# Graph network on one core: nineteen places gathered instead of sixteen, by the last edges in static spans

## The chip, the cores and the metric

One core of a Trainium2 chip. The metric is the time on the device in microseconds, from the first to the last instruction of one launch. TensorE multiplies matrices (PE in the profile; PEld is its loading of the stationary operand), VectorE is DVE, ScalarE is ACT, GpSimd is POOL, and SyncE (SP) only issues DMAs.

## The reference, cut to what matters

```python
# 3125 nodes x 128 features; 103125 edges sorted by target (50000 both ways, and one loop per node)
deg = max(number of edges into each node, 1); deg_isqrt = deg ** -0.5
h = relu(layernorm(x))
feat = h
for i in range(10):                                   # ten hops
    agg = segment_sum(feat[src] * (deg_isqrt[dst] * deg_isqrt[src])[:, None], dst)
    feat = layer_reg[i] * (agg * 0.9 + 0.1 * h) + (1 - layer_reg[i]) * feat
x = x + feat
emb = relu(layernorm(x))
for _ in range(4):                                    # four message steps
    m = (emb @ W_msg.T + b_msg).reshape(n, 4, 128)    # a message per node and edge type
    r = segment_sum(m[src, edge_type], dst)
    emb = gru_cell(r, emb, w_ih, w_hh, b_ih, b_hh)
x = x + emb
```

## The kernel before

Node n is at place n // 25 (0 to 124, a partition) and in tile n % 25. The program has three stages.

**Counting (up to about 405 us).** The edges, in 825 chunks of 125, are turned into a matrix of counts: how many edges of each type lead from which node to which node. For each target place, GpSimd copies a window of chunks, VectorE marks places and nodes with comparisons (L1218, L1220), ScalarE and VectorE weigh the marks, and TensorE counts by matmuls (L793). For every block of eight places, ScalarE takes the counts out of PSUM and parts them into bytes (L603, L614, `part_lane`), in two buffers by turns; SP stores each block to HBM (L373, in SP's own DMA queue, behind the loads of the edges, of the chunk bounds and of x), and ScalarE, before it writes a buffer again, waits until the block two before is stored. VectorE adds the digits for the hops (`sum_digits`, L1244 to L1248). At the end of this stage a flag is made; if anything did not fit, the whole kernel takes a general path instead.

**Ten hops (to about 1108 us).** 25 tile sums a hop, each of 25 matmuls with 256 columns (L1016); VectorE makes new features of each (L1427 to L1448) and feeds TensorE's next hop. Beside three of the last hops it does small preparations, tile by tile: `scales_beside`, `edges_beside` (15 operations on the edges to be gathered) and `targets_beside` (eight markings, L1617).

**Four message steps (from about 1108 us).** TensorE makes messages, 25 tiles (L875); VectorE adds the bias and splits them in two halves of f16 (L1688, L1681), with ScalarE between (L686). SP stores them to HBM in five pieces (`STORED`, L417). For the places 0 to 108 ("dense"), the sums over edges are matmuls of messages against counts, which VectorE unpacks from bytes type by type (`unpack`, L1519): seven blocks of four or three tiles (436 or 327 columns), per block four types x 25 tiles x 2 halves (L912). Pass (k, t) is block k, type t, 50 matmuls. In block 0, passes 0 and 1 are woven into the making of the messages. For the places 109 to 124 ("picked"), GpSimd gathers the message of each edge by indirect DMAs of 125 rows (L508), 120 a step in 24 lots of five, into four shelves by turns; it starts when all messages are stored. TensorE adds a lot with ten matmuls of 50 columns (L926) against marks of the targets, after the passes that `LOTS_AT` lists, the last after (5, 2). A shelf is filled again when its lot is used.

Each block and the picked places are a turn: ScalarE (L694) and VectorE (L1702) scale and split the sums, TensorE makes 18 products for the gates (L895), and both engines update the embedding (L699 to L721 and L1708 to L1721). `ORDER` puts the picked turn between the dense blocks 5 and 6. The gates of block k-1 follow pass (k, 0), those of the picked turn follow (6, 1), and the first two messages of the next step follow (6, 2); they need the whole picked turn. Today the sums of the picked turn are taken together with those of dense block 5, before the update of block 5.

## Time and profile before

| | |
|---|---|
| median of 3 runs | 2251.32 us (2249.81 to 2252.12) |
| profiled execution | 2250.78 us, span of instructions 2248.9 us |
| busy: TensorE, VectorE, ScalarE, GpSimd | 2064.0, 1346.0, 495.3, 885.8 us |
| dense matmuls (L912) | 5600, 960.8 us busy |
| gathers (L508) | 480, 616.6 us busy |
| matmuls of picked rows (L926) | 960, 36.6 us busy |

The span is the time from the first to the last instruction, 1.9 us less than the execution's own time. A duration of a matmul holds the fill and drain of the array and overlaps with its neighbours, so prices are taken from the distance of starts.

### The profile page before, as it was taken

The page shows a single profiled execution, that of the slowest core. Times are in us where ns is not written, and L with a number is a line of the kernel's source. Part 1 is how long each engine was busy: PE and PEld are TensorE (multiplying, and loading weights), DVE is VectorE, ACT ScalarE, POOL GpSimd, SP SyncE. Part 2 cuts the span into 40 slices and gives each one's busy share as a digit, 9 for nine tenths or more (in the row PEclk, how much of TensorE's full clock was granted, in tenths as well). Part 3 has the DMA queues.
Part 4 walks back from the last instruction along what each step waited for, and adds up shares of the span by engine and source line. Part 5 has one row for each costly group of instructions (what it writes and reads, how often), then busy time and mean ns, then how long its engine had stood idle before and what let it go on. Part 6 is the DMA issues. An engine that isn't in the chain of part 4 may idle for free.

```text
span 2248.9 us, 42235 instructions
## 1 busy us (share of the span) xinstructions
PE 2064.0 (92%) x15410; PEld 1443.1 (64%) x16017; DVE 1346.0 (60%) x2875; ACT 495.3 (22%) x1130; POOL 885.8 (39%) x1022
## 2 busy tenths in 40 slices
PE   3666665899999999999899999999999999999998
PEld 2333333899989988898655576555765557655576
DVE  8999998777777778786842236422354223553233
ACT  4989887200000000000210002100022000220001
POOL 4978773000000000000058860488604886048870
PEclk9555555899999999999999999999999999999999
DMA  2000000000000000002431111311103111033111
GB/s 83 24 35 35 24 35 36 30 1 2 1 2 2 2 1 2 1 1 91 145 93 42 42 34 40 99 41 42 36 23 113 41 43 37 24 112 70 41 39 31
DMA packets 62730, 89.73 MB, mean 40 GB/s; under 512 B 31953, under 2 KB 48927, under 8 KB 59654
## 3 DMA queue, kind: packets, MB, share of 16 engines
q1 hardware_dynamic: 21185, 54.88, 7.4%
q0 software_dynamic: 38400, 31.28, 6.0%
q8 instruction: 121, 1.98, 0.4%
q10 hardware_dynamic: 2944, 0.93, 0.2%
q14 instruction: 80, 0.66, 0.1%
HBM read 47.48 MB, written 39.05 MB: 38 GB/s over the span
## 4 chain that ended last, share of the span: by engine, by line
PE 75%; DVE 16%; issue 4%; DVEq 3%; ACT 2%; POOL 0%; POOLq 0%; DMA 0%; ACTq 0%
PE ps L912 39%; PE ps L1016 28%; PE ps L895 4%; DVE marks L1218 3%; DVEq L1205 2%; DVE m_full L1688 2%; DVE m_parts L1681 2%; DVE weighed L1223 1%; PE ps L926 1%; DVE dig L1246 1%; DVE big L1248 1%; PE ps L875 1%; PE ps L837 1%; PE ps L1001 1%; DVE hot_pair L1220 1%
## 5 line engine op out<-in xcount | busy, mean ns | idle before, releaser
L508 POOL DMA_INDIRECT big<-messages_by_edge_kind,edge_row x480 | 616.6, 1285 | 1156.7 <-issue 876.2
L912 PE MATMUL ps<-slots,m_parts 125*128 125x436 fp8e4 (+1 forms) x5600 | 960.8, 330 | 4.5 <-DVE m_parts L1681 3.2
L912 PEld LDWEIGHTS ps<-slots,m_parts 125*128 125x128 f16 x5600 | 539.9, 98 | 360.6
L1016 PE MATMUL ps<-parts,big 125*128 125x256 f16 x6125 | 669.0, 273 | 1.1 <-DVEq L1630 1.1
L1016 PEld LDWEIGHTS ps<-parts,big 125*128 125x128 fp8e4 x6125 | 590.7, 98 | 64.1
L1519 DVE TENSOR_SCALAR slots<-big 128x1400 int32<-128x1400 int32 (+1 forms) x224 | 196.5, 920 | 259.5 <-PE ps L912 241.3
L793 PE MATMUL ps<-hot_pair,weighed 125*128 125x228 f16 x1000 | 219.5, 372 | 118.4 <-ACT weighed L621 73.1
L793 PEld LDWEIGHTS ps<-hot_pair,weighed 125*128 125x128 f16 x1000 | 118.0, 124 | 219.8 <-ACT weighed L621 181.3
L621 ACT ACTIVATE weighed<-marks,win_w 125x128 f16<-125x128 f16 x625 | 194.5, 390 | 40.7 <-DVE marks L1218 40.7
L560 ACT ACTIVATE rs<-rs 125x25 f32<-125x25 f32 (+3 forms) x5 | 1.1, 216 | 697.5 <-DVE rs L1088 697.5
L1708 DVE SCALAR_TENSOR_TENSOR gate_r<-ps,over,gate_r 128x436 f32<-128x436 f32 (+2 forms) x32 | 20.0, 624 | 213.6 <-PE ps L895 169.6
L1220 DVE TENSOR_TENSOR hot_pair<-iota_pair,win_key 125x1824 f16<-125x1824 f16 x125 | 137.6, 1101 | 0.0
L694 ACT ACTIVATE r_parts<-ps,over 128x436 f16<-128x436 f32 (+2 forms) x32 | 18.3, 586 | 532.5 <-PE ps L912 493.2
L1446 DVE SCALAR_TENSOR_TENSOR hop_tmp<-ps,coef,g 125x128 f32<-125x128 f32 x250 | 87.3, 349 | 79.8 <-PE ps L1016 76.6
L1702 DVE SCALAR_TENSOR_TENSOR r_parts<-ps,over,r_parts 128x436 f16<-128x436 f32 (+2 forms) x32 | 19.7, 625 | 191.4 <-ACT r_parts L694 106.1
L462 POOL COPY win_place<-tab 125x16 f16 x125 | 70.3, 563 | 80.4 <-PE ps L793 52.5
L1218 DVE TENSOR_TENSOR marks<-iota_row,win_place 125x1024 f16<-125x1024 f16 x125 | 85.8, 686 | 15.0 <-PE ps L793 10.3
L1448 DVE SCALAR_TENSOR_TENSOR hop_tmp<-ps,coef,hop_tmp 125x128 f32<-125x128 f32 x250 | 87.7, 351 | 8.8
L875 PE MATMUL ps<-w_parts,emb_parts 128*125 128x512 f16 x300 | 81.3, 384 | 9.0 <-DVE m_full L1688 9.0
L1427 DVE TENSOR_SCALAR parts<-hop_tmp,scale 125x128 f16<-125x128 f32 x225 | 64.4, 286 | 36.2 <-DVE hop_tmp L1448 26.9
L1441 DVE SCALAR_TENSOR_TENSOR g<-hd,anchor,hop_tmp 125x128 f32<-125x128 f32 x225 | 79.0, 351 | 9.7 <-DVE hop_tmp L1440 1.5
L686 ACT ACTIVATE m_parts<-m_full 125x512 f16<-125x512 f32 x100 | 62.5, 630 | 99.5 <-DVE m_full L1688 85.0
(231 smaller groups left out, 1553.2 us busy)
## 6 DMA issues: line engine op xcount, KB each, us to landing
messages_by_edge_kind<-m_parts SPq DMA_DIRECT2D x20, 1120.0 KB
packed_counts<-packed SPq DMA_DIRECT2D x16, 625.0 KB, 2.9
big<-messages_by_edge_kind,edge_row POOLq DMA_INDIRECT x480
big<-packed_counts SPq DMA_DIRECT2D x4, 1400.0 KB, 6.4
big<-packed_counts SPq DMA_DIRECT2D x3, 1050.0 KB, 5.8
messages_by_edge_kind<-m_parts SPq DMA_DIRECT2D x20, 130.0 KB
hd<-in_x SPq DMA_DIRECT2D x1, 1562.5 KB
x_again<-in_x SPq DMA_DIRECT2D x1, 1562.5 KB
```

The lines of the kernel that those rows point to most:

```text
L508: pool.indirect_dma_start(out=picked[0:CH, r, w, :, :].rearrange("p h f -> p (h f)"), out_offset=None, in_=m_dram[:, :], in_offset=bass.In ...
L621: act.activation(weighed[0:CH, b, w, :], marks[0:CH, b, w, :], ACT.Copy, scale=win_w[0:CH, v, w:w + 1]).then_inc(s_weighed, 1)
L793: last = pe.matmul(ps[:, j, 0:KP], weighed[0:CH, b, w, :], hot_pair[0:CH, b, w, :], start=w == 0, stop=w == W - 1, skip_group_check=True)
L875: last = pe.matmul(ps[0:Q, 6 + a % 2, :], emb_parts[:, h, a, :], w_parts[:, w, :], start=n == 0, stop=n == 2)
L895: last = pe.matmul(out, g_parts[:, w, j * F:(j + 1) * F], value(h), start=start and m == 0, stop=stop and m == 2)
L912: last = pe.matmul(ps[:, k % 2, 0:SIZES[k] * QD], m_parts[0:Q, a, t, h, :], slots_f8[0:Q, t % 2, 0:SIZES[k], a, 0:QD], start=a == 0 and t ...
L1016: last = pe.matmul(ps[:, n % RING, 0:2 * F], tot_f8[0:Q, c, a, :], both((parts0, parts1)[par], a), start=a == 0, stop=a == TILES - 1)
L1218: TT(by_two(marks[0:CH, b, :, :], 128), row(iota_row[0:CH, :], W, 128), each(win_place[0:CH, v, :, :], W, 128), ALU.is_equal).then_inc(s_m ...
L1220: TT(by_two(hot_pair[0:CH, b, :, :], KP), row(iota_pair[0:CH, :], W, KP), each(win_key[0:CH, v, :, :], W, KP), ALU.is_equal).then_inc(s_pa ...
L1446: step(STT(out=hop_tmp[0:Q, 0, :], in0=bank[:, 0:F], scalar=column(coef, c), in1=tile_of(g, c), op0=ALU.mult, op1=ALU.add))
L1448: step(STT(out=hop_tmp[0:Q, 1, :], in0=bank[:, F:2 * F], scalar=column(coef, c), in1=hop_tmp[0:Q, 0, :], op0=ALU.mult, op1=ALU.add))
L1519: last = TS(slots[:, t % 2, a:z].bitcast(I32).rearrange("p (n b w) -> p n b w", b=NBD, w=2), big1[:, first:first + size * TILE_D].bitcast( ...
```

## The change

It moves three places, 106 to 108, from the dense to the picked part (`QD` 109 to 106), so that a dense block has 424 or 318 columns and the picked turn 475 instead of 400. The gathered edges are now simply the last 16,640 edges, 130 gathers of 128 rows a step in 26 lots, whatever node they lead to; those that lead to earlier places get no mark. Each gather marks targets in a static span of 40 nodes (`BASES`), so the matmuls have 40 columns, and since spans overlap, one matmul with zeros clears the whole bank first. The last two lots come after pass (6, 0). SP loads the targets, sources and types of these edges directly, one edge to a partition, so every element of 4 bytes stands alone; these three loads come in SP's queue right behind the load of x. VectorE works out rows and marks from them in nine operations (`late_edges`) ahead of the last two `sum_digits`, and marks in seven pieces beside one hop; the staging on GpSimd and `edges_beside` are gone. ScalarE and VectorE take the picked sums after the update of dense block 5 instead of before it. The messages are stored in six pieces, the last one of two tiles. The diff, cut to its core:

```diff
@@ -44,25 +44,30 @@
 EMB_BANK = [5, 6, 7, 0, 1, 2, 3]
 OUT_BANK = [6, 7, 1, 6, 7, 1, 0]
 ROWS_A = 112
-QD = 109
+QD = 106
 NBD = (QD + BQ - 1) // BQ
 QS = NBD * BQ
 TILE_D = TILES * QS
-GW = 15
-PC = 2 * TILES
-PAIRS = (Q - QD) // 2
+GE = 128
+GATHERS = 130
+FIRST_EDGE = E - GATHERS * GE
+PC = 40
+PICKED = TILES * (Q - QD)
+BASE_STEP = 5
+BASE_ROWS = (GATHERS + BASE_STEP - 1) // BASE_STEP
+BASE_AT = PICKED - (250 * GATHERS - 125) // 66 - PC // 2
+BASES = [min(max(BASE_AT + 19 * (j // BASE_STEP) + 4 * (j % BASE_STEP), 0), PICKED - PC) for j in range(GATHERS)]
+MARKED = 21
 ORDER = [("dense", 0), ("dense", 1), ("dense", 2), ("dense", 3), ("dense", 4), ("dense", 5), ("picked", 0), ("dense", 6)]
 TURNS = len(ORDER)
 TURN_OF = {what: u for u, what in enumerate(ORDER)}
 LOT = 5
-LOTS = PAIRS * GW // LOT
+LOTS = (GATHERS + LOT - 1) // LOT
+LOT_SIZE = [min(LOT, GATHERS - LOT * lot) for lot in range(LOTS)]
 SHELVES = 4
-USES = LOTS // SHELVES
-LOTS_AT = {(1, 0): (0, 1), (1, 1): (2,), (1, 2): (3,), (1, 3): (4, 5), (2, 0): (6,), (2, 1): (7,), (2, 2): (8, 9), (2, 3): (10,),
-           (3, 0): (11, 12), (3, 1): (13,), (3, 2): (14,), (3, 3): (15,), (4, 0): (16, 17), (4, 1): (18,), (4, 3): (19, 20),
-           (5, 0): (21,), (5, 1): (22,), (5, 2): (23,)}
+LOTS_AT = {(1, 0): (0, 1), (1, 1): (2, 3), (1, 2): (4,), (1, 3): (5,), (2, 0): (6, 7), (2, 1): (8,), (2, 2): (9,), (2, 3): (10,), (3, 0): (11, 12), (3, 1): (13,), (3, 2): (14,), (3, 3): (15,), (4, 0): (16, 17), (4, 1): (18,), (4, 2): (19,), (5, 0): (20, 21), (5, 1): (22,), (5, 2): (23,), (6, 0): (24, 25)}
 RING_AT = (TILES * TILE_D + 63) // 64 * 64
-STORED = [(0, 5), (5, 10), (10, 15), (15, 20), (20, 25)]
+STORED = [(0, 5), (5, 10), (10, 15), (15, 20), (20, 23), (23, 25)]
@@ -368,6 +376,10 @@
             sp.dma_start(hd[0:Q, :, :].rearrange("p c f -> p (c f)"), x_v).then_inc(s_x, 16)
+            with nc.allow_non_contiguous_dma("last edges, one to a partition"):
+                for to, a in ((late_target, dst), (edge_row, src), (late_type, edge_type)):
+                    sp.dma_start(to[0:GE, :], a[FIRST_EDGE:E].rearrange("(j p) -> p j", p=GE)).then_inc(s_late, 16)
             for blk in range(NB):
...
@@ -501,13 +506,13 @@
                 for s in range(STEPS):
                     pool.wait_ge(s_mst, 16 * 2 * len(STORED) * (s + 1))
                     for lot in range(LOTS):
-                        r = lot % SHELVES
-                        pool.wait_ge(s_got_used[r], USES * s + lot // SHELVES + 1)
-                        for w in range(LOT):
+                        turn, r = divmod(LOTS * s + lot, SHELVES)
+                        pool.wait_ge(s_got_used[r], turn + 1)
+                        for w in range(LOT_SIZE[lot]):
                             at = lot * LOT + w
                             pool.indirect_dma_start(
-                                out=picked[0:CH, r, w, :, :].rearrange("p h f -> p (h f)"), out_offset=None, in_=m_dram[:, :],
-                                in_offset=bass.IndirectOffsetOnAxis(ap=edge_row[0:CH, at:at + 1], axis=0)).then_inc(s_got[r], 16)
+                                out=picked[0:GE, r, w, :, :].rearrange("p h f -> p (h f)"), out_offset=None, in_=m_dram[:, :],
+                                in_offset=bass.IndirectOffsetOnAxis(ap=edge_row[0:GE, at:at + 1], axis=0)).then_inc(s_got[r], 16)
...
@@ -709,9 +714,10 @@
                     if what == "dense":
                         act.wait_ge(s_slot_free, TYPES * (BLOCKS * s + i + 1) + 2)
                         sum_high(ps[:, i % 2, 0:SIZES[i] * QD], r_parts[:, u % 2, 0, 0:SIZES[i] * QD])
-                    if u + 1 < TURNS and ORDER[u + 1][0] == "picked":
-                        act.wait_ge(s_got_used[SHELVES - 1], USES * s + USES + 1)
-                        sum_high(picked_sums(0), picked_parts(0, u + 1, 0))
+                    else:
+                        turn, r = divmod(LOTS * (s + 1) - 1, SHELVES)
+                        act.wait_ge(s_got_used[r], turn + 2)
+                        sum_high(picked_sums(0), picked_parts(0, u, 0))
...
@@ -919,12 +926,15 @@
             def picked_rows(s, lot):
-                r, (pair, first) = lot % SHELVES, divmod(lot * LOT, GW)
-                wait_alone(s_got[r], 16 * LOT * (USES * s + lot // SHELVES + 1))
-                for w in range(LOT):
+                turn, r = divmod(LOTS * s + lot, SHELVES)
+                wait_alone(s_got[r], 16 * shelf_rows(LOTS * s + lot))
+                if lot == 0:
+                    pe.matmul(ps[:, 6, 0:PICKED], zeros[0:GE, :], hot_room[0:GE, 0:PICKED].bitcast(F8), start=True, stop=False, skip_group_check=True)
+                for w in range(LOT_SIZE[lot]):
+                    at = lot * LOT + w
                     for h in range(2):
-                        last = pe.matmul(ps[:, 6, pair * PC:(pair + 1) * PC], picked[0:CH, r, w, h, :], hot_to_f8[0:CH, pair, first + w, :],
-                                         start=first + w == 0 and h == 0, stop=first + w == GW - 1 and h == 1, skip_group_check=True)
+                        last = pe.matmul(ps[:, 6, BASES[at]:BASES[at] + PC], picked[0:GE, r, w, h, :], hot_to_f8[0:GE, at, :],
+                                         start=False, stop=at == GATHERS - 1 and h == 1, skip_group_check=True)
                 last.then_inc(s_got_used[r], 1)
             def gnn_step(s, more_steps):
...
+            def late_edges():
+                at = slice(0, GATHERS)
+                rel, base, low = late_rel[0:GE, at], late_base[0:GE, at], late_low[0:GE, at]
+                target, kind, within, row = late_target[0:GE, :], late_type[0:GE, :], win_to[0:GE, :], edge_row[0:GE, :]
+                dve.wait_ge(s_late, 48)
+                step(TS(base, base, 0.0, float(PICKED - PC), ALU.max, ALU.min))
+                step(TS(rel, target, -float(TILES * QD), None, ALU.add))
+                step(TT(within, rel, base, ALU.subtract))
+                step(TS(low, within, 0.0, None, ALU.is_lt))
+                step(STT(out=low, in0=rel, scalar=0.0, in1=low, op0=ALU.is_ge, op1=ALU.mult))
+                step(STT(out=low, in0=within, scalar=PC - 0.5, in1=low, op0=ALU.is_gt, op1=ALU.add))
+                step(dve.tensor_reduce(over1[0:GE, 2:3], low, AX.X, ALU.add))
+                step(TS(over1[0:GE, 2:3], over1[0:GE, 2:3], -4.0, None, ALU.mult))
+                STT(out=row, in0=row, scalar=float(TYPES), in1=kind, op0=ALU.mult, op1=ALU.add).then_inc(s_rows, 1)
             def onehots_general(n, q, b, m):
@@ -1291,6 +1311,7 @@
                 block_of(blk, blk % 2)
             for q in range(BQ * (NB - 1), Q):
                 onehots(q, q % DEPTH, q % WINDOWS)
+            late_edges()
             sum_digits(NB - 2, 0)
             sum_digits(NB - 1, 1)
...
-            def mark_targets(pair):
-                at = win_to[0:CH, pair * GW:(pair + 1) * GW]
-                TT(hot_to[0:CH, pair, :, :], iota_to[0:CH, :].rearrange("p (o n) -> p o n", o=1).broadcast_to([CH, GW, PC]),
-                   at.rearrange("p (m o) -> p m o", o=1).broadcast_to([CH, GW, PC]), ALU.is_equal).then_inc(s_sel, 1)
+            def mark_targets(piece):
+                a, z = piece * MARKED, min((piece + 1) * MARKED, GATHERS)
+                TT(hot_to[0:GE, a:z, :], iota_to[0:GE, :].rearrange("p (o n) -> p o n", o=1).broadcast_to([GE, z - a, PC]),
+                   win_to[0:GE, a:z].rearrange("p (m o) -> p m o", o=1).broadcast_to([GE, z - a, PC]), ALU.is_equal).then_inc(s_sel, 1)
...
-                def edges_beside(c):
-                    pieces = edge_parts()
-                    if c in range(3, 3 + len(pieces)):
-                        pieces[c - 3]()
                 def targets_beside(c):
-                    if c in range(2, 2 + 2 * PAIRS, 2):
-                        mark_targets(c // 2 - 1)
+                    if c % 3 == 2 and c // 3 * MARKED < GATHERS:
+                        mark_targets(c // 3)
                 with dve.Fori(0, HOPS // 2 - 2) as i:
...
-                for h, beside in ((HOPS - 4, scales_beside), (HOPS - 3, edges_beside), (HOPS - 2, targets_beside)):
+                for h, beside in ((HOPS - 4, scales_beside), (HOPS - 3, targets_beside), (HOPS - 2, None)):
...
@@ -1757,8 +1740,6 @@
                             add_results((0, 1, 2))
                         sum_low(turn, ps[:, i % 2, 0:n], r_parts[:, u % 2, 1, 0:n], r_parts[:, u % 2, 0, 0:n])
                         if not last:
-                            if after[0] == "picked":
-                                sum_low(turn + 1, picked_sums(after[1]), picked_parts(after[1], u + 1, 1), picked_parts(after[1], u + 1, 0))
                             unpack(s, i + 1, 1)
                             meanwhile = lambda: unpack(s, i + 1, 2)
                         elif more_steps:
@@ -1771,6 +1752,8 @@
                     update(step, turn, n, emb[:, tiles, places],
                            lambda m: m[:, 0:n].rearrange("p (c q) -> p c q", q=places.stop - places.start), meanwhile)
                     dve.sem_inc(s_emb, 1)
+                    if after and after[0] == "picked":
+                        sum_low(turn + 1, picked_sums(after[1]), picked_parts(after[1], u + 1, 1), picked_parts(after[1], u + 1, 0))
                     if what == "dense" and not last:
                         unpack(s, i + 1, 3)
                     if more_steps:
```

In parts not shown, the waits count 26 lots of up to five gathers, the flag also sums what falls outside a span (one more matmul), and GpSimd makes the spans' bases and the zeros at the start.

## Rows read from the trace of the kernel before

**Rows 1.** The page, first part: busy us, share of the span, instructions.
```profile
PE 2064.0 (92%) x15410; PEld 1443.1 (64%) x16017; DVE 1346.0 (60%) x2875; ACT 495.3 (22%) x1130; POOL 885.8 (39%) x1022
```

**Rows 2.** Busy us by stretch: length, then each engine (instructions), TensorE clock, DMA share, GB/s.
```profile
41.00:380.00 339.00, 219.89 (x1001) 118.14 (x1001) 319.61 (x455) 305.78 (x799) 259.62 (x508) 0.58 0.07 29
405.00:1108.00 703.00, 695.06 (x6300) 621.50 (x6607) 534.44 (x1641) 17.10 (x48) 0.38 (x1) 0.99 0.06 19
1145.00:2249.00 1104.00, 1086.96 (x7267) 657.74 (x7538) 408.00 (x589) 141.19 (x228) 616.62 (x480) 1.00 0.19 50
```

**Rows 3.** Groups by form, TensorE: count, busy us, mean ns, idle before.
```profile
L912 PE MATMUL ps<-slots,m_parts 125*128 125x436 fp8e4 x3200 | 616.9, 350 | 4.5 <-DVE m_parts L1681 3.2 <-DVE slots L1519 1.3
...
L912 PE MATMUL ps<-slots,m_parts 125*128 125x327 fp8e4 x2400 | 343.8, 304 | 0.0
```

**Rows 4.** TensorE in order of time: start us, us, instruction.
```profile
1169.02 0.73 PE L895 MATMUL ps<-emb_parts,g_parts 128*128 128x436 f16 x3
...
1172.36 0.70 PE L926 MATMUL ps<-hot_to,big 125*128 125x50 fp8e4 x20
1172.92 9.47 PE L912 MATMUL ps<-slots,m_parts 125*128 125x436 fp8e4 x50
1182.23 0.42 PE L926 MATMUL ps<-hot_to,big 125*128 125x50 fp8e4 x10
1182.50 9.47 PE L912 MATMUL ps<-slots,m_parts 125*128 125x436 fp8e4 x50
...
1296.73 7.17 PE L912 MATMUL ps<-slots,m_parts 125*128 125x327 fp8e4 x50
1303.74 0.41 PE L926 MATMUL ps<-hot_to,big 125*128 125x50 fp8e4 x10
```

**Rows 5.** VectorE, and TensorE after it, while messages are made, in order of time.
```profile
1397.98 0.69 DVE L1688 SCALAR_TENSOR_TENSOR m_full<-ps,bias_msg 125x512 f32<-125x512 f32 x1
...
1420.59 0.69 DVE L1688 SCALAR_TENSOR_TENSOR m_full<-ps,bias_msg 125x512 f32<-125x512 f32 x1
...
1425.14 28.05 PE L912 MATMUL ps<-slots,m_parts 125*128 125x436 fp8e4 x150 [0.34 <-DVE slots L1519]
```

**Rows 6.** TensorE at a step's end, in order of time.
```profile
1366.50 0.74 PE L895 MATMUL ps<-emb_parts,g_parts 128*128 128x400 f16 x3
1367.08 0.67 PE L895 MATMUL ps<-r_parts,g_parts 128*128 128x400 f16 x3
1367.59 0.74 PE L895 MATMUL ps<-emb_parts,g_parts 128*128 128x400 f16 x3
...
1376.76 1.46 PE L875 MATMUL ps<-w_parts,emb_parts 128*125 128x512 f16 x6
```

**Rows 7.** VectorE at the counting's end and in a hop, in order of time.
```profile
374.04 0.81 DVE L1244 TENSOR_SCALAR dig<-packed 128x1250 int32<-128x1250 int32 x1 [5.03 <-ACT packed L614]
...
901.96 0.21 DVE L1588 TENSOR_SCALAR hot_to<-hot_to 125x120 int32<-125x120 int32 x1
```

**Rows 8.** GpSimd's gathers of one step, the first and last of 120.
```profile
1428.82 1.21 POOL L508 DMA_INDIRECT big<-messages_by_edge_kind,edge_row  x1 [92.58 <-DMA messages_by_edge_kind<-m_parts]
...
1617.51 1.21 POOL L508 DMA_INDIRECT big<-messages_by_edge_kind,edge_row  x1 [0.30 <-issue]
```

**Rows 9.** DMA from 16.5 to 17 us; the packed stores (KB, us to landing); ScalarE at 106.
```profile
q10 hardware_dynamic: 333, 0.00, 37.9%
...
packed_counts<-packed SPq DMA_DIRECT2D x16, 625.0 KB, 2.9
...
106.15 1.71 ACT L614 ACTIVATE packed<-words 128x1800 uint8<-128x1800 uint8 x1
```

**Rows 10.** VectorE and ScalarE around the picked turn, in order of time.
```profile
1363.54 0.50 DVE L1717 TENSOR_TENSOR hd<-cand,gate_r 128x327 f32<-128x327 f32 x1
1364.13 0.48 ACT L690 ACTIVATE emb_parts<-hd 128x327 f16<-128x327 f32 x1 [2.55 <-DVEq L1773]
...
1374.65 0.58 DVE L1721 SCALAR_TENSOR_TENSOR emb_parts<-hd,emb_parts 128x400 f16<-128x400 f32 x1 [0.68 <-ACT emb_parts L690]
```

75 lines of the change are left out of this document (20 added, 55 removed).

## The prediction, made blind

> **What bounds the kernel now.** I read the page's busy shares first, then the busy time by stretch, because one share over a program with three stages hides its limits. TensorE is busy 92% of the span [rows 1]. By stretch it is 65% busy at a clock of 0.58 while the edges are counted (41 to 380 us), where VectorE has 94%; 99% busy in the ten hops; and 98% busy at full clock in the four message steps from 1145 us on [rows 2]. So in the steps a microsecond taken from TensorE is a microsecond of the span, unless another engine paces that place; in the counting it is not. Grouping the instructions by form then shows where those 1,104 us go: 5,600 dense matmuls, 3,200 with 436 moving columns and 2,400 with 327 [rows 3]. Their recorded durations overlap, so I take their price from the order in time: 50 of 436 columns start at 1172.92 and the next group starts at 1182.23, 186.2 ns each; 50 of 327 columns take 7.01 us, 140.2 ns each [rows 4]. The slope is 46.0/109 = 0.422 ns a column.
>
> **The dense part.** Nineteen places are gathered where sixteen were, so a dense block is 4 x 106 = 424 columns wide where it was 436, or 318 where it was 327. Each step has 800 matmuls of the first kind and 600 of the second: 800 x 12 x 0.422 = 4.05 us and 600 x 9 x 0.422 = 2.28 us, 6.33 us a step. Not all of it is a gain. While the messages of a step are made, VectorE runs without a pause at 1.413 us a tile (16 tiles from 1397.98 to 1420.59), and TensorE's first matmul after it waited for VectorE's slots [rows 5]. TensorE's savings in the first two passes of block 0 (100 matmuls x 5.07 ns = 0.51 us) become waiting there. That leaves 5.82 us a step, 23.3 us in all.
>
> **The gates.** Each dense turn has 18 gate products, four turns with 12 columns fewer and three with 9: 75 x 18 x 0.422 = 0.57 us saved a step, 0.07 of it behind VectorE at the step's end. The picked turn grows from 400 to 475 columns. Three products on the embedding take 0.58 us and three on the sums 0.51 us, start to start [rows 6], that is 193 and 170 ns; the first reads 25 short runs, and I add 75 x 0.422 = 32 ns to each of the 18: 0.57 us. Net 0.07 us lost a step, 0.3 us in all.
>
> **The picked rows.** Ten of today's matmuls of 50 columns take 0.27 us and twenty 0.56 us [rows 4], 27.5 ns each with their wait. There will be 260 a step where there are 240, with 40 columns each. No row has 40. If a column is worth 0.422 ns also here, one takes 23.3 ns and the step's 6.06 us replace 6.60; if something other than the columns holds them at 27.5 ns, it is 7.15 us. So -0.54 or +0.55 us a step, equally near the one row there is; I take 0 and keep both ends, plus or minus 2.2 us. The new matmul that clears the bank has 475 columns, 0.20 us a step, 0.8 us in all.
>
> **Work that I cost at nothing.** On VectorE the nine preparing operations on 130 elements come at the end of the counting, just ahead of a place where it stood idle for 5.03 us until ScalarE had packed its bytes; a like operation on 120 elements took 0.21 us [rows 7], and with the gap of a chain that is some 0.26 to 0.31 us. Nine are 2.3 to 2.8 us, and fit; without that idle they would cost all of it. Fifteen such operations leave the hops and eight markings become seven of 840 elements, one tile in three: VectorE is 76% busy there beside a TensorE at 99% [rows 2], and catches up in between. GpSimd's staging of pairs goes; what followed it there waited for the degrees anyway. VectorE's start has three tiny operations fewer (at 0.2 us each, 0 to 0.6 us gained; I take 0.3), the flag one matmul more (0.1 us lost).
>
> **The gathers.** GpSimd issues 120 a step, without a pause, the first at 1428.82 and the last at 1617.51: 1.586 us apart [rows 8]. For 130 the last is issued at 1633.4 and, with 2.9 us from issue to landing as the small packed stores have [rows 9], there at 1636.3. When does TensorE want it? From 1425.14 on, 14 passes of 9.06 us, 9 of 6.82, gates of 4 x 3.25 and 2 x 2.45 (today 3.34 between 1169.02 and 1172.36, [rows 4]) and 24 lots of 0.27 give 1637.9: 1.6 us of slack. The last store of messages, now two tiles instead of five, lets GpSimd begin up to 2 us sooner. So no wait, but a thin margin.
>
> **The picked turn's sums, now later.** ScalarE and VectorE sum it up only after the update of dense block 5, which ends at 1364.04; ScalarE's copy ends at 1364.61 [rows 10]. With some 0.65 us for each of the two sums (0.50 us for 327 columns and 0.58 for 400 give 1.1 ns a column) and 0.1 us of gaps, the sums are there at 1366.0. TensorE wants them at 1366.9: pass (6,1) began 7.01 us before the gates of 1366.50 [rows 6], and lots and a shorter pass make it 1359.49 + 0.56 + 6.82. That is 0.9 us to spare. What is late next: the picked embedding, finished at 1375.23 [rows 10] and wanted at 1376.76 [rows 6]. It moves by 0.38 (later gates) + 0.38 (12 wider products) + 9 x 0.08 (wider operations) to 1376.7, the demand to 1377.5. Hidden too, by 0.8 us.
>
> **The sum:** -23.3 + 0.3 + 0.8 - 0.3 + 0.1 = -22.4 us. Against the profiled execution, 2250.78 us (span 2248.9), that is 2228.4; its time is within 0.6 us of the median of 2251.32, and I say 2228.7.
>
> **Rivals.** (1) *The edge loads hold up the counting.* SP's three new loads bring 3 x 16,640 single elements of 4 bytes, in the queue ahead of the sixteen packed stores. ScalarE packs block 2 at 106.15 [rows 9], into a buffer that the store of block 0 must have left: the loads must be through by about 103 us. In the half microsecond from 16.5 on, the bias loads moved 333 packets in 37.9% of 16 engines [rows 9], 9.1 ns of an engine each: 49,920 x 9.1 / 16 = 28 us, and as they begin behind the load of x (I estimate between 12 and 30 us), done by 59 us at the latest. At the rate of that row itself, 666 a microsecond, 75 us, done between 87 and 105. In time, or just so. But no row shows such a stream sustained. From about 600 a microsecond down it is late; at 200, 250 us of loading put off the counting by about 150 us, near 2375 us. It decides whether this ends slower: a rate under 450 (gain eaten up, about 20 us late). For it: the number of packets, and that everything in the queue waits behind them. Against: both rates. The Trainium skill has a rule against this edit (DMA: Bandwidth & Descriptors, Rules for kernel authors): a strided last dimension becomes one descriptor per element. By it the count of 49,920 stands, and the time is the one above; the trace agrees in so far as the bias loads appear as hundreds of packets. A second form of this rival is at the start: ScalarE asks for its biases just after SP's loads are issued, and should they have to wait until one to three of the loads are made up, at the above rates 9.5 to 25 us each, VectorE would begin to count that much later less some 5 us: up to 2299 us. The issues of the bias loads are short whatever they carry, which speaks against it. The Trainium skill describes such a sharing (Perfetto Trace Analysis, DMA Instruction, HWDGE: the issuing engines share one descriptor generator and lock it); no row here shows it at work. (2) *The gathers run late.* If 128 rows cost 128/125 of 125 rows, the last one is 5 us later, and TensorE waits 1.4 to 3.4 us a step; with the sums of the picked turn late by as much as half a microsecond too, 6 to 16 us are given back: 2235 to 2245 us. For it: slacks of 0.8 to 1.6 us. Against: the pace of the issues looks fixed, 1.21 us in nearly all. (3) *The change does not do what it says:* a node outside its static span would set the flag and send the kernel down its general path, many times slower. Worked out from the inputs, all targets lie 0 to 39 within their spans of 40, and place 106 begins at chunk 698, above the 692 that is asked for. Under 1%.
>
> **How the numbers follow.** The forecast case has 0.71 (2224 to 2234 us: the bounds of the picked matmuls, 2.2 us, and as much again for the gaps that I took over), the late gathers or sums 0.13, the edge loads 0.15 (0.03 of it ending within 0.2% of today, 0.12 above), the flag the rest. What a measurement of this kernel can tell from no change is about 0.2%, 4.5 us; faster by more is 0.71 + 0.13, 0.84 in all, same 0.03, slower 0.13. The range 2223 to 2243 holds the first case and most of the second; the likeliest one's own is 2224 to 2234.
>
> **What would show it.** Right: 50 matmuls of 424 columns in 9.06 us and of 318 in 6.82; no wait of TensorE on the picked rows, on the sums of the picked turn or on the embedding at the step's end; four steps of 5 to 6 us less each; the counting ending where it ended. Wrong: packed stores that land late or ScalarE idle near 106 us; a start of the counting after 41 us; a wait of TensorE's weight load ahead of lots 20 to 25; picked matmuls at 27.5 ns.

## The result: slower by 7.9%, and where the time went

The changed kernel takes 2428.27 us (median of 4 runs, 2423.9 to 2436.79) against 2251.49 us: ratio 1.079, 95% interval 1.076 to 1.082. Forecast were 2228.7 us and a range of 2223 to 2243. Its profiled execution took 2436.79 us, with a span of 2435.1.

From the page of the kernel after: TensorE's busy time, its clock in 40 slices, and the DMA queues (packets, MB, share).

```profile
PE 2123.7 (87%) x15496; PEld 1465.9 (60%) x16111; DVE 1337.5 (55%) x2865; ACT 495.3 (20%) x1130; POOL 794.9 (33%) x1040
...
PEclk9555556999999999999899898999998998999989
...
q0 software_dynamic: 16640, 34.11, 5.4%
```

TensorE is busy for longer than before with less work [rows 1]. Queue q0 carries the gathers: 16,640 packets for 520 gathers, 32 each; in the page of before they were 38,400 for 480, 80 each. The last digits of the clock row fall below 9 again and again, where it stood at full clock before. The counting and the hops did not move: messages begin at 1108.98 us (1108.55 before). All of the loss is in the four steps, which the stretch from 1145 us on shows:

```profile
1145.00:2435.00 1290.00, 1148.10 (x7352) 680.74 (x7632) 400.86 (x589) 141.33 (x228) 522.34 (x519) 0.92 0.16 45
```

1290 us, against 1104 [rows 2], with 0.92 of the full clock instead of 1.00. The groups of TensorE and GpSimd in the kernel after (count, busy us, mean ns, idle before and what ended it) name the new kind of idle time:

```profile
L919 PE MATMUL ps<-slots,m_parts 125*128 125x424 fp8e4 (+1 forms) x5600 | 1005.9, 337 | 70.1 <-issue 64.7 <-DVE m_parts L1664 3.2 <-DVE slots L1539 1.5
...
L882 PE MATMUL ps<-w_parts,emb_parts 128*125 128x512 f16 x300 | 84.7, 397 | 22.5 <-DVE m_full L1671 22.5
...
L936 PE MATMUL ps<-hot_to,big 128*128 128x40 fp8e4 x1040 | 47.2, 182 | 45.0 <-issue 45.0
```

```profile
L513 POOL DMA_INDIRECT big<-messages_by_edge_kind,edge_row x520 | 523.8, 1007 | 1442.8 <-issue 881.0 <-DMA messages_by_edge_kind<-m_parts 290.0 <-PE ps L936 271.8
```

64.7 + 45.0 = 109.7 us of TensorE's idle time ended with "issue": the profile shows no engine and no transfer that released it. Below, such time is called idle without a releaser. Such a place, in order of time (TensorE, then GpSimd, then the stretch with its clock, 0.70; the last group is cut off by the window's end at 1173 us):

```profile
1141.55 20.96 PE L919 MATMUL ps<-slots,m_parts 125*128 125x424 fp8e4 x116 [0.39 <-DVE slots L1539]
1163.21 0.70 PE L919 MATMUL ps<-slots,m_parts 125*128 125x424 fp8e4 x3 [0.71 <-issue]
1164.64 0.34 PE L919 MATMUL ps<-slots,m_parts 125*128 125x424 fp8e4 x1 [0.73 <-issue]
1166.04 0.53 PE L919 MATMUL ps<-slots,m_parts 125*128 125x424 fp8e4 x2 [1.07 <-issue]
...
1171.64 1.57 PE L919 MATMUL ps<-slots,m_parts 125*128 125x424 fp8e4 x4 [0.89 <-issue]
```

```profile
1143.27 1.29 POOL L513 DMA_INDIRECT big<-messages_by_edge_kind,edge_row  x1 [738.38 <-issue]
1144.87 0.94 POOL L513 DMA_INDIRECT big<-messages_by_edge_kind,edge_row  x1 [0.30 <-issue]
...
1167.81 0.94 POOL L513 DMA_INDIRECT big<-messages_by_edge_kind,edge_row  x1 [0.30 <-issue]
```

```profile
1163.00:1172.00 9.00, 3.83 (x12) 1.00 (x12) 0.00 (x0) 0.31 (x1) 4.53 (x5) 0.70 0.16 44
```

Until 1162.5 us the matmuls run at 179 ns each, all inputs being there. Then they come one to three at a time, 1.4 us apart, until 1171.64. GpSimd's gathers are new there too: 0.94 us and a gap of 0.30 us, where each took 1.21 us before [rows 8]. The first twenty run from 1143.27 to 1167.81; the stall begins at the fifteenth and ends 3.8 us after the last one's start. So it goes in every step. Runs of five gathers back to back do no harm; in the runs of 10 to 20 the stalls begin at the 8th to 15th gather and end 2 to 4 us after the last one's start. Beside passes of 424 columns (a matmul each 0.18 us) they begin at the 12th to 15th, beside those of 318 (0.135 us) at the 8th to 11th. After a stall the clock is at its lower level (1.2 GHz) for a while: the granted share is 0.50 from 1204 to 1214.3 us, and the 50 matmuls from 1211.12 on take 10.5 us instead of 9.0.

Not only TensorE's matmuls are late. ScalarE takes the sums of dense block 0 when the 100th of the matmuls from 1141.55 on is done, which ends at 1159.6 us, before the first gap. Here it starts 12.0 us after that, when the stall is over; with 125 rows and ten instructions (a version below) the same matmul ends at 1160.03 and ScalarE starts 0.04 us after it:

```profile
1171.69 0.61 ACT L699 ACTIVATE r_parts<-ps,over 128x424 f16<-128x424 f32 x1 [33.32 <-remote]
```

```profile
1160.07 0.61 ACT L700 ACTIVATE r_parts<-ps,over 128x424 f16<-128x424 f32 x1 [21.31 <-PE ps L920]
```

### The profile page after: what moved, and what is told of

It is laid out like the page before. It is cut to its first block, busy times and chain, and to the rows that moved or that the text cites. A ratio compares the mean times of both kernels' runs of the same rounds, so it can differ in the third digit from the quotient of the medians.

```text
span 2435.1 us, 42381 instructions
## 1 busy us (share of the span) xinstructions
PE 2123.7 (87%) x15496; PEld 1465.9 (60%) x16111; DVE 1337.5 (55%) x2865; ACT 495.3 (20%) x1130; POOL 794.9 (33%) x1040
## 3 DMA queue, kind: packets, MB, share of 16 engines
q0 software_dynamic: 16640, 34.11, 5.4%
## 4 chain that ended last, share of the span: by engine, by line
PE 71%; DVE 15%; issue 9%; ACT 2%; DVEq 2%; POOLq 0%; POOL 0%; DMA 0%; ACTq 0%
PE ps L919 37%; PE ps L1026 26%; PE ps L902 4%; DVE marks L1222 2%; DVE m_full L1671 2%; DVEq L1209 2%; DVE m_parts L1664 2%; PE ps L936 1%; DVE weighed L1227 1%; DVE dig L1250 1%; DVE big L1252 1%; ACT weighed L626 1%; PE ps L843 1%; PE ps L882 1%; PE ps L1011 1%
## 5 line engine op out<-in xcount | busy, mean ns | idle before, releaser
L919 PE MATMUL ps<-slots,m_parts 125*128 125x424 fp8e4 (+1 forms) x5600 | 1005.9, 337 | 70.1 <-issue 64.7
L513 POOL DMA_INDIRECT big<-messages_by_edge_kind,edge_row x520 | 523.8, 1007 | 1442.8 <-issue 881.0
L919 PEld LDWEIGHTS ps<-slots,m_parts 125*128 125x128 f16 x5600 | 554.6, 101 | 456.2 <-issue 140.8
L1539 DVE TENSOR_SCALAR slots<-big 128x1400 int32<-128x1400 int32 (+1 forms) x224 | 189.2, 888 | 372.6 <-remote 192.6
L699 ACT ACTIVATE r_parts<-ps,over 128x424 f16<-128x424 f32 (+2 forms) x32 | 18.7, 584 | 720.5 <-PE ps L919 585.2
L1685 DVE SCALAR_TENSOR_TENSOR r_parts<-ps,over,r_parts 128x424 f16<-128x424 f32 (+2 forms) x32 | 20.0, 624 | 263.9 <-ACT r_parts L699 263.9
L1691 DVE SCALAR_TENSOR_TENSOR gate_r<-ps,over,gate_r 128x424 f32<-128x424 f32 (+2 forms) x32 | 20.0, 624 | 203.3 <-PE ps L902 171.4
L882 PE MATMUL ps<-w_parts,emb_parts 128*125 128x512 f16 x300 | 84.7, 397 | 22.5 <-DVE m_full L1671 22.5
L476 POOL COPY win_place<-tab 125x16 f16 x125 | 76.9, 615 | 81.4 <-PE ps L799 56.6
L936 PE MATMUL ps<-hot_to,big 128*128 128x40 fp8e4 x1040 | 47.2, 182 | 45.0 <-issue 45.0
L1671 DVE SCALAR_TENSOR_TENSOR m_full<-ps,bias_msg 125x512 f32<-125x512 f32 x100 | 68.1, 689 | 33.4 <-PE ps L882 13.4
```

The source lines that it names most:

```text
L513: pool.indirect_dma_start(out=picked[0:GE, r, w, :, :].rearrange("p h f -> p (h f)"), out_offset=None, in_=m_dram[:, :], in_offset=bass.In ...
L882: last = pe.matmul(ps[0:Q, 6 + a % 2, :], emb_parts[:, h, a, :], w_parts[:, w, :], start=n == 0, stop=n == 2)
L919: last = pe.matmul(ps[:, k % 2, 0:SIZES[k] * QD], m_parts[0:Q, a, t, h, :], slots_f8[0:Q, t % 2, 0:SIZES[k], a, 0:QD], start=a == 0 and t ...
L1539: last = TS(slots[:, t % 2, a:z].bitcast(I32).rearrange("p (n b w) -> p n b w", b=NBD, w=2), big1[:, first:first + size * TILE_D].bitcast( ...
L1671: STT(out=m_full[0:Q, a % 2, :], in0=ps[0:Q, 6 + a % 2, :], scalar=1.0 / EMB, in1=bias_msg[0:Q, :], op0=ALU.mult, op1=ALU.add).then_inc(s_ ...
```

## The experiments

**One constant: 125 rows to a gather.**

```diff
-GE = 128
+GE = 125
```

> One constant of the changed kernel is set back: 125 edges to a gather where it has 128, still 130 gathers (they then begin at edge 86,875, and all nodes of the last nineteen places still lie within their spans of 40). In the changed kernel TensorE stands idle in the middle of passes with no releaser (64.7 us in 95 places on the dense matmuls, 45.0 us in 48 places on the picked ones), always some 15 gathers into a run of gathers 1.25 us apart; with 125 rows the kernel before issued them 1.51 us apart. Theory A (the gathers' pace, or their shape on the DMA engines, starves TensorE): issues of 1.21 us again, no idle places without a releaser, and the time that the prediction's sum gave, 2224 to 2236 us. Theory B (the order of the lots, the longer row of places or the later sums of the picked turn do it): the stalls stay and the time stays within 1% of 2428 us.

Measured: 2241.16 us, ratio 0.9951 (0.9934 to 0.9968) to the kernel before: 187 us less than with 128 rows. That is theory A, the gathers' pace or shape. No idle time of TensorE in the steps is without a releaser, and the packets are 80 a gather again. The order of the lots and the later sums, theory B, are out. But it is 12.5 us above the forecast, and that has one place, at each of the first two steps' ends (VectorE, TensorE, and the packets of DMA queue 14, which carries instructions, from 1388 to 1397 us):

```profile
1388.47 0.49 DVE L1704 SCALAR_TENSOR_TENSOR emb_parts<-hd,emb_parts 128x318 f16<-128x318 f32 x1
1395.35 1.29 DVE L1671 SCALAR_TENSOR_TENSOR m_full<-ps,bias_msg 125x512 f32<-125x512 f32 x2 [6.39 <-issue]
```

```profile
1396.19 1.08 PE L882 MATMUL ps<-w_parts,emb_parts 128*125 128x512 f16 x2 [8.46 <-DVE m_full L1671]
```

```profile
q14 instruction: 3, 0.02, 0.8%
```

VectorE finishes a step's last update and then does nothing for 6.39 us, although TensorE's product for it is done (the three matmuls before 1385.6 us); TensorE runs dry for 8.46 us. Just then three packets of 8 KB come in on the instruction queue. It is the place where VectorE's loop over the first three steps returns to its start. The kernel before shows no such packets there, and TensorE 1.91 us of idle time.

**The kernel before with 128 rows.**

```diff
+            pool.memset(edge_row[:, :], 0)
...
-                                out=picked[0:CH, r, w, :, :].rearrange("p h f -> p (h f)"), out_offset=None, in_=m_dram[:, :],
-                                in_offset=bass.IndirectOffsetOnAxis(ap=edge_row[0:CH, at:at + 1], axis=0)).then_inc(s_got[r], 16)
+                                out=picked[0:128, r, w, :, :].rearrange("p h f -> p (h f)"), out_offset=None, in_=m_dram[:, :],
+                                in_offset=bass.IndirectOffsetOnAxis(ap=edge_row[0:128, at:at + 1], axis=0)).then_inc(s_got[r], 16)
```

> The kernel before, with gathers of 128 rows in place of 125: the three extra partitions have row number 0 (set once by GpSimd) and TensorE doesn't read them. All else stays, 120 gathers a step, places 109 on, the old order. Theory A: issues of 0.94 us at a pitch of 1.25 us, stalls of TensorE without a releaser, and a loss in proportion to the gathers, 480/520 of some 200 us: 2400 to 2440 us. Theory B: the pitch may change, but no stalls: 2249 to 2254 us.

Measured: 2365.16 us, 1.049 (1.046 to 1.052). Its groups on TensorE:

```profile
L913 PE MATMUL ps<-slots,m_parts 125*128 125x436 fp8e4 (+1 forms) x5600 | 1009.2, 336 | 67.8 <-issue 62.9 <-DVE m_parts L1682 3.2 <-DVE slots L1520 1.3
...
L927 PE MATMUL ps<-hot_to,big 125*128 125x50 fp8e4 x960 | 38.5, 186 | 4.4 <-issue 4.3
```

62.9 + 4.3 = 67.2 us without a releaser, and 2.9 more in the gates' products (L896), come with the rows alone, in the old order and the old number of gathers. The loss is 114 us, less than the 150 to 190 expected: 480 gathers cost 0.24 us each here, 520 some 0.35 in the changed kernel. The traces show one run of twenty gathers a step here and two there, 102 idle places without a releaser against 146; whether that is all of the difference was not tried.

**Slower gathers, fewer shelves, half the bytes.** GpSimd clears a small tile after each gather (0.22 us for 128x128, 0.33 for 128x256); or it may run ahead by ten gathers instead of twenty, with the lots spread anew; or each gather brings half a row, and TensorE uses the high half twice, so that this version leaves out the low parts of the picked messages and gives other sums.

```diff
+                            pool.memset(filler[:, :], 0.0).then_inc(s_fill, 1)
+                            pool.wait_ge(s_fill, GATHERS * s + at + 1)
```

```diff
-SHELVES = 4
...
+SHELVES = 2
...
```

```diff
-                                out=picked[0:GE, r, w, :, :].rearrange("p h f -> p (h f)"), out_offset=None, in_=m_dram[:, :],
+                                out=picked[0:GE, r, w, 0, :], out_offset=None, in_=m_dram[:, :].rearrange("n (h f) -> (n h) f", h=2),
...
```

> The changed kernel with 128 rows, but GpSimd clears a tile of 128x128 f16 that nobody reads after each gather and waits for it (0.20 us in the profile, and a gap): the pitch should go from 1.25 to about 1.5 us, with packets, rows and order as they are. Theory A1 (the pace): the stalls are gone or nearly, 2226 to 2245 us. Theory A2 (the shape: sixteen packets of 4096 bytes at once, one on each DMA engine, whatever the pace): the stalls stay, 2400 us or more. Theory B: as A2.

> The changed kernel with 128 rows and two shelves instead of four, and the lots spread as two after the first pass of each block and one after each other pass. GpSimd can then run ahead by ten gathers at most, where stalls begin after some fifteen in a row. If the length of a run decides: hardly a stall; TensorE may wait for lots by up to 0.5 us behind each first pass (five a step), so 2230 to 2260 us. If only the number of gathers or their shape counts: 2400 us or more.

> The changed kernel with 128 rows, but each gather brings 256 bytes a row instead of 512 (the table is read as twice as many rows of half the length, with the same row numbers), and TensorE uses the one half twice. It leaves the low parts of the picked messages out and sums other rows; all instructions of TensorE, their number and their waits stay. Theory A1 (the pace of the issues): pitch 1.25 us and the stalls stay, 2400 to 2440 us. Theory A3 (the bytes that the sixteen DMA engines write at once): stalls halved or gone, under 2350 us.

> 128 rows, ten added instructions, and a clearing of 128x256 f16 after each gather instead of 128x128, so that the pitch goes from 1.44 us (the first paced run: 2269.7 us, some short stalls of 0.6 to 6.5 us left in the later half of a step) to about 1.55 us, as 125 rows have it. Pace theory (each gather takes some resource for a time between 1.25 and 1.5 us, a faster pace fills it up): no stall without a releaser is left; TensorE may wait for the last lots, up to 5 us a step; 2226 to 2250 us. Shape theory (a remainder comes from the sixteen packets at once): short stalls as in the first paced run, and 2250 us or more.

Measured: at a pitch of 1.44 us 2269.66 us (1.0061, 1.0041 to 1.0081); with two shelves 2364.41 us (1.050, 1.049 to 1.052); with half the bytes at the old pace 2439.27 us (1.084, 1.082 to 1.086); at 1.55 us, with the ten instructions of the next part, 2260.93 us (1.0044, 1.0027 to 1.0061). The groups of TensorE at 1.44 us, and at 1.55 us:

```profile
L923 PE MATMUL ps<-slots,m_parts 125*128 125x424 fp8e4 (+1 forms) x5600 | 943.8, 324 | 13.0 <-issue 6.3 <-DVE m_parts L1668 3.3 <-DVE slots L1543 1.6
...
L940 PE MATMUL ps<-hot_to,big 128*128 128x40 fp8e4 x1040 | 40.8, 180 | 5.3 <-issue 3.2 <-DMA big<-messages_by_edge_kind,edge_row 2.0
```

```profile
L924 PE MATMUL ps<-slots,m_parts 125*128 125x424 fp8e4 (+1 forms) x5600 | 933.5, 325 | 5.1 <-DVE m_parts L1671 3.4 <-DVE slots L1546 1.6
...
L941 PE MATMUL ps<-hot_to,big 128*128 128x40 fp8e4 x1040 | 40.3, 181 | 28.0 <-DMA big<-messages_by_edge_kind,edge_row 28.0
```

At 1.44 us 9.5 us without a releaser are left, at 1.55 us none: with 128 rows and 32 packets a gather as before, pace alone removes these stalls. Both times are above what was expected. The version at 1.44 us still holds the loss at the steps' ends that the first experiment showed (TensorE waits 23.8 us there, against 10.7 at 1.55 us). At 1.55 us there are 28.0 us of waiting for gathered rows, since the last of 130 gathers now comes 215 us after the first (205 us with 125 rows); some 8 us above 2225.56 us, the time with 125 rows and ten instructions, have no account here. Half the bytes (17.07 MB on q0 instead of 34.11) did not lessen the loss: 104.2 + 6.6 = 110.8 us without a releaser. Two shelves were to shorten the runs to ten; lots are used while others are fetched, so runs of 15 came about, and it stalled in these and in some runs of ten, from the 9th to the 14th gather on: the run tells less than I expected of it, and 59.8 us without a releaser were left.

**127 rows.**

```diff
-GE = 128
+GE = 127
```

> The changed kernel with 127 rows to a gather in place of 128 (begin at edge 86,615), all else as it is. If it is the even split (128 rows in sixteen packets of 4096 bytes, 32 packets a gather, against 80 with 125 rows) that makes an issue 0.94 us instead of 1.21 us, then 127 rows behave as 125: pitch near 1.5 us, hardly an idle place of TensorE without a releaser, 2239 to 2246 us. If the loss grows with the rows or bytes of a gather: between, nearer to 2428 us, some 2370 to 2410 us.

Measured: 3162.26 us, 1.405 (1.403 to 1.408). Wrong by far: 127 rows are not "as 125". SP's last edge load, ScalarE in the counting, GpSimd in a step, and TensorE's wait for picked rows:

```profile
126.14 97.33 SPq L381 DMA_DIRECT2D hot_to<-in_edge_type  x1
```

```profile
323.46 1.70 ACT L619 ACTIVATE packed<-words 128x1800 uint8<-128x1800 uint8 x1 [217.13 <-DMA packed_counts<-packed]
```

```profile
1362.38 2.55 POOL L513 DMA_INDIRECT big<-messages_by_edge_kind,edge_row  x1 [0.30 <-issue]
```

```profile
L936 PE MATMUL ps<-hot_to,big 127*128 127x40 fp8e4 x1040 | 50.1, 195 | 544.8 <-DMA big<-messages_by_edge_kind,edge_row 544.7
```

A load to 127 partitions holds SP for 97.33 us; ScalarE stands for 217.13 us until a buffer of packed counts has left behind them, and that is the prediction's rival 1, fully. A gather takes 2.55 us, and TensorE waits 544.7 us for rows. The same load holds SP for 9.44 us with 128 rows and 20.06 us with 125 (the changed kernel, then the version with 125 rows):

```profile
39.15 9.44 SPq L381 DMA_DIRECT2D hot_to<-in_edge_type  x1
```

```profile
50.01 20.06 SPq L381 DMA_DIRECT2D hot_to<-in_edge_type  x1
```

The Trainium skill has the rule for it (DMA: Bandwidth & Descriptors, Why a DMA increments its semaphore by 16 and not by 1): a transfer is spread over the largest number of engines up to 16 that divides its slowest dimension, so 128 rows over 16, 125 over 5, 127 over 1. Per engine and microsecond that makes 16,510 / 97.33 = 170 elements with 127 rows and 16,250 / 20.06 / 5 = 162 with 125; with 128, 16,640 / 9.44 / 16 = 110. The trace agrees for one and five engines; with sixteen each passes a third fewer elements. The time that SP is held is not the time to landing: with 128 rows the third load landed 21.4 us after its issue, at 60.6 us.

**Ten instructions, five, 128.** VectorE clears one element of an unread tile n times, right behind the preparing of the last edges, where it is idle.

```diff
             late_edges()
+            for n in range(10):
+                dve.memset(unread[:, n:n + 1], 0.0)
```

> The kernel with 125 rows to a gather (2241.2 us) and ten clearings of one element each on VectorE, of a tile that nobody reads, behind the preparing of the last edges, where VectorE stands idle anyway. VectorE's loop over the first three steps has the same 281 instructions as before the change, but begins ten instructions earlier in VectorE's program. At its two returns VectorE stands idle for 6.39 and 6.36 us with no releaser (to 1395.35 and 1681.89), TensorE for 8.46 us behind it, and three packets of the instruction queue of 8 KB come in just then (about 1390.8, 1393.3 and 1395.6 us); the kernel before has neither. Theory C (the loop's position in the code decides whether its beginning must be loaded again at each return): with ten instructions ahead of it the idle places go, and 2226 to 2231 us. Theory D (VectorE waits there for something that the new order of the work makes late): 2240 to 2243 us.

> As the one with the ten added instructions, with 127 gathers a step instead of 130 (127 x 125 = 15,875 edges, which still hold all of the last nineteen places; the loop's position is kept). With 130, GpSimd paces the end of the gathers: TensorE waited 0.85 and 1.36 us for gathered rows in two of the steps. Three gathers fewer are 4.8 us of GpSimd and six picked matmuls of 27.5 ns a step, 0.7 us in all. If the gathers' pace still costs something: the waits go and it is 1 to 4 us below the version with 130; if not, 0.7 us below it, which five rounds hardly tell. Theory C gives 2224 to 2230 us, theory D 2237 to 2242 us.

> 125 rows with five added instructions of VectorE ahead of its loop instead of ten. If a place in the code between five and ten instructions off is what counts, the reload stays (idle 6.4 us at both returns, 2241 us); if between none and five, it is gone (2226 us). It tells only how near the edge the loop lies; a time between the two would speak against the position as cause.

> 125 rows with 128 added instructions. An instruction packet of 8 KB holds 128 instructions if one is 64 bytes (an estimate from nothing but the sizes: the loop's 281 instructions and three packets at its return fit it). If the position within such packets decides, 128 more is the old position: idle 6.4 us at both returns again, three packets there, and 2241 us, whereas ten more cured it. If it is the distance from the start of the code or the number of instructions, it is cured as with ten: 2226 us.

> The changed kernel (128 rows, 2428 us) with the ten added instructions of VectorE and nothing else. With 125 rows they took 15.6 us away (2241.2 to 2225.6). If the two costs are separate and add up: 2428 - 13 to 16 = 2412 to 2415 us, no 6.4 us idle place of VectorE at the returns of its loop, and the stalls of TensorE without a releaser as before (some 110 us in all). If the loop's reload was part of the gathers' interference: the time stays near 2428 us, or the stalls shrink with it.

Measured: 125 rows with ten 2225.56 us (0.9893, 0.9876 to 0.9909); with five 2224.95 us (0.9884, 0.9864 to 0.9904); with 128 instructions 2245.28 us (0.9974, 0.9961 to 0.9987). With ten, TensorE's waits at the steps' ends fall from 23.6 to 9.2 us in all, 14.4 of the 15.6 us. With 128 the idle places of 6.38 and 6.37 us and the three packets are back (23.6 us again), so what counts is the position within something of 128 instructions (or a divisor), not the amount of code. That is theory C, the loop's position in the code. The Trainium skill says of it (Runtime: NRT & Kernel Launch, Instruction fetch mechanics) that a taken branch whose target isn't among the pages at hand must load its page before it goes on; the packets at the return agree. 127 gathers instead of 130 gave 2225.29 us: no difference from 130 that can be told; the pace of the gathers costs nothing more. With 128 rows the ten instructions took 25.5 us off (2402.77 us; 1.067, 1.065 to 1.069), more than the 15.6 us with 125 rows; 107.0 us without a releaser stayed. The two costs are separate, but they don't simply add up.

125 rows with five or ten instructions, at 2225 us, is the best version: 1.1% faster than before.

**The cost by itself, in the hops.** 60 more gathers of 16 bytes a row, into a tile nobody reads, at the start of the hops.

```diff
+                for n in range(60):
+                    pool.indirect_dma_start(
+                        out=side[0:128, n, :], out_offset=None, in_=x[:, :].rearrange("n (h f) -> (n h) f", f=4),
+                        in_offset=bass.IndirectOffsetOnAxis(ap=side_row[0:128, 0:1], axis=0)).then_inc(s_side, 16)
```

> The disputed cost by itself: the kernel with 125 rows and ten added instructions (2225.6 us) has 60 more gathers, back to back, at the start of the ten hops, where GpSimd is idle and TensorE busy 99% with another kind of product (256 columns, f16 by fp8). Each fetches 128 rows of 16 bytes of the features into a tile that nobody reads. Supply theory (fast issues starve TensorE whatever it computes): stalls without a releaser from about the 14th gather on, some 75 us of gathers with TensorE losing a fifth to a half of the time behind it: 10 to 30 us more, 2236 to 2256 us. Local theory (it is the shelves, the picked tile or the messages' table that collide with TensorE's reads in the steps): no loss, 2223 to 2228 us.

> The same 60 added gathers in the hops with 125 rows each, issued 1.51 us apart. Under either theory no stall, 2223 to 2228 us; a loss here would mean that any gather costs TensorE time.

> The 60 added gathers in the hops with 128 rows at 1.25 us, but after each ten GpSimd waits until they have landed and clears a small tile ten times (some 5 us more). Filling-up theory (something fills by some 0.1 to 0.2 us of work a gather at this pace, and TensorE stalls once it is full, after 13 to 15 gathers): no stall, 2223 to 2228 us, although each gather in a group is as fast as in the one before. If the short distance of two gathers itself is what costs: six tenths or more of the loss of the run without rests.

> The changed kernel with 128 rows and ten added instructions (2402.8 us), GpSimd resting after each ten gathers of the steps by six clearings of a small tile (some 3 us). Mean pitch 1.6 us as with 125 rows, last gather about 210 us after the first. Filling-up theory: hardly a stall without a releaser, perhaps waits for the last lots up to 3 us a step, 2225 to 2240 us. If the short distance itself costs: 2350 us or more.

Measured: with 128 rows 2299.55 us, 74 us above the 2225.56 without them, where 10 to 30 were expected; with 125 rows 2229.61 us, 4 us above. TensorE in the hops with 128 rows, VectorE there, and the stretch from 425 to 503 us with 128 and with 125 rows:

```profile
424.83 4.40 PE L1038 MATMUL ps<-parts,big 125*128 125x256 f16 x37 [0.66 <-DVEq L1632]
430.38 0.27 PE L1038 MATMUL ps<-parts,big 125*128 125x256 f16 x1 [1.15 <-issue]
431.79 0.27 PE L1038 MATMUL ps<-parts,big 125*128 125x256 f16 x1 [1.14 <-issue]
...
466.14 0.37 PE L1038 MATMUL ps<-parts,big 125*128 125x256 f16 x1 [2.43 <-issue]
468.94 0.37 PE L1038 MATMUL ps<-parts,big 125*128 125x256 f16 x1 [2.43 <-issue]
...
503.24 2.08 PE L1038 MATMUL ps<-parts,big 125*128 125x256 f16 x9 [1.00 <-issue]
```

```profile
434.65 0.29 DVE L1461 TENSOR_SCALAR parts<-hop_tmp,scale 125x128 f16<-125x128 f32 x1 [0.80 <-issue]
...
437.45 0.35 DVE L1464 SCALAR_TENSOR_TENSOR parts<-hop_tmp,scale,parts 125x128 f16<-125x128 f32 x1 [1.05 <-issue]
```

```profile
425.00:503.00 78.00, 15.87 (x69) 6.80 (x70) 10.94 (x34) 0.00 (x0) 52.18 (x56) 0.56 0.05 2
```

```profile
425.00:503.00 78.00, 75.61 (x684) 67.05 (x717) 63.12 (x187) 0.00 (x0) 59.86 (x51) 1.00 0.08 3
```

69 matmuls in 78 us, where there are 684. The stall begins at 429.2 us, at the eighth gather, and in its 74 us TensorE gets 32 matmuls through, at first 1.4 us apart, later mostly 2.8. It needs none of the steps' tiles and only 16 bytes a row. VectorE is held up too: in a chain whose gaps are mostly 0.15 us with 125 rows, it has gaps of 0.80, 0.75 and 1.05 us. With a rest after each ten it is 2266.40 us, 41 us above: neither theory's number. TensorE stalls from the seventh or eighth gather of each ten and runs on in the rest:

```profile
432.87 10.12 PE L1043 MATMUL ps<-parts,big 125*128 125x256 f16 x76 [0.45 <-issue]
443.85 0.60 PE L1043 MATMUL ps<-parts,big 125*128 125x256 f16 x4 [0.85 <-issue]
445.29 0.60 PE L1043 MATMUL ps<-parts,big 125*128 125x256 f16 x4 [0.84 <-issue]
...
449.54 10.15 PE L1043 MATMUL ps<-parts,big 125*128 125x256 f16 x74 [1.01 <-issue]
```

In the steps, rests of some 3 us bring 128 rows from 2402.77 to 2248.93 us (0.9989, 0.998 to 0.9999), where it was to be 2225 to 2240 us. Its profiled execution, the slowest of eleven (2260.87 us), has 11.9 + 2.9 us without a releaser and 2.9 more in the gates' products left. So it takes a run of gathers, as if something filled up, and sooner in the hops (7 gathers, a matmul each 0.13 us) than in the steps' first passes (12 to 15, one each 0.18 us).

## Why the prediction was wrong, by its own steps

**The step that failed: the gathers, and "the pace of the issues looks fixed".** I took GpSimd's pitch of 1.586 us over [rows 8] to gathers of another shape, and asked only whether they could be late (rival 2). They came faster, and no step or rival had a price for that. What the runs showed in its place: 0.94 us and a gap of 0.30 us, 1.25 us apart, and TensorE idle without a releaser beside it. It cost 187 us by medians (2428.3 to 2241.2). Of the 212 us by which the steps from 1145 us on are longer than with 125 rows and ten instructions,

```profile
1145.00:2223.00 1078.00, 1060.60 (x7354) 661.38 (x7634) 410.84 (x589) 141.33 (x228) 666.41 (x520) 1.00 0.20 53
```

```profile
L920 PE MATMUL ps<-slots,m_parts 125*128 125x424 fp8e4 (+1 forms) x5600 | 928.9, 324 | 5.1 <-DVE m_parts L1667 3.4 <-DVE slots L1542 1.6
...
L883 PE MATMUL ps<-w_parts,emb_parts 128*125 128x512 f16 x300 | 82.3, 388 | 9.2 <-DVE m_full L1674 9.2
```

109.7 are idle places without a releaser, 1148.10 - 1060.60 = 87.5 are more busy time for the same matmuls, and 22.5 - 9.2 = 13.3 are waits at the steps' ends. Of the 87.5 I estimate some 65 us as the lower clock (from start to start, 213 matmuls of 424 columns take 343 ns instead of 179, and 152 of 318 columns 260 ns instead of 135, and some others) and some 24 as matmuls that a gap cuts off from the next one, so that their fill and drain, 0.34 us for 424 columns instead of 0.18, overlaps with nothing. The row of 125-row gathers was the nearest row, but not a bound: its form changed.

**The second step: "VectorE's loops" had none.** The fifteen operations that leave and the nine that come were costed by their durations. The prediction did not ask where they leave the loop in the code: 15.6 us with 125 rows.

**The rest held.** With both removed the kernel takes 2225.56 us (forecast 2228.7; the case's own range was 2224 to 2234), by these terms (125 rows, ten instructions):

```profile
1449.95 9.13 PE L920 MATMUL ps<-slots,m_parts 125*128 125x424 fp8e4 x50
1458.92 0.69 PE L937 MATMUL ps<-hot_to,big 125*128 125x40 fp8e4 x20
...
1569.58 6.92 PE L920 MATMUL ps<-slots,m_parts 125*128 125x318 fp8e4 x50
1576.34 0.41 PE L937 MATMUL ps<-hot_to,big 125*128 125x40 fp8e4 x10
...
1614.82 0.42 PE L937 MATMUL ps<-hot_to,big 125*128 125x40 fp8e4 x10 [0.69 <-DMA big<-messages_by_edge_kind,edge_row]
```

- Dense: 50 matmuls start to start in 8.97 us (forecast 9.06; 9.31 before [rows 4]) and 6.76 us (6.82; 7.01 before). 14 x 0.34 + 12 x 0.25 = 7.8 us saved a step where I had 5.82: the slope of 0.422 ns a column was taken from between the two widths and was too low here.
- Gates: 3.27 us (1445.91 to 1449.18), forecast 3.25; the picked turn's 3.81 us against 3.26, 0.55 more (0.57). The zeros: 0.20 us. Picked matmuls of 40 columns: 27.5 ns, as with 50, so the upper bound, 0.55 us a step, held and not the middle that I took. Together a step saves 6.9 us: TensorE's first full pass begins at 1419.03 in the second step and at 1141.94 in the first, 277.1 us apart against 284.0 (1425.14 and 1141.14).
- Work at nothing: the nine operations took 2.6 us (2.3 to 2.8) and fitted the idle place, the markings hid, TensorE waited neither for the picked sums nor for the embedding. The last gather came 204.8 us after the first (204.6 forecast); TensorE waited 0.69 us for rows, once, so "thin margin" was right and "no wait" just not. The wait stands ahead of lot 23, after pass (5, 2); the prediction had worked out the slack of the last lot alone, for which TensorE did not wait.
- Rival 1 did not occur with 128 rows, whose loads were the fastest of the three: begun at 10.8 us and landed at 60.6, 49,920 elements in 50 us, some 1,000 a microsecond, between the two rates that I had. It did occur in full with 127 rows: its rate hung on the number of rows, which I had not weighed.

## What to carry to other kernels

A gather with another number of rows is another instruction: its issue time, its packets and the loads beside it must be looked up or measured anew, and a faster issue can cost more than a slow one. Idle time in mid-pass that nothing released, with GpSimd issuing gathers back to back beside it, is a sign of this; pacing GpSimd is a quick test. When instructions are added or taken away ahead of a long loop, look at its return for instruction packets, and shift it by a few instructions if they are there.

## What was not expected of the hardware

- GpSimd's issue of a gather takes 0.94 us with 128 rows, 1.21 with 125, 2.55 with 127; with 32, 80 and 272 packets.
- With sixty gathers 1.25 us apart, TensorE got 32 matmuls through in a stall of 74 us, where 650 run with gathers of 125 rows; at 1.55 us apart no idle time without a releaser was left in the steps. What is lacking then stays open: not data, and halving the bytes did not help; in the longest stall no packet came on queue 8, which by its times and number I take for TensorE's instructions, the last having begun 8.9 us ahead of it and the next 3 us after it.
- The lack is not TensorE's alone: ScalarE took sums 12.0 us after the matmul that completed them, which was done before TensorE's first gap, and VectorE has gaps of up to 1.05 us in its own chain. That speaks for signals between engines, or something all of them share, rather than for TensorE's own instructions; no run here tests it.
- A loop on VectorE, 281 instructions by my count, costs 6.4 us at each return or nothing, by its position in the code.
